# VectorE's residual ahead of the other tile's statistics, and a new order of rounding where the projections end

## The diff under test

In VectorE's order, step 24 loses the low part of the fifth group's outputs, which now comes in step 25, right after that step's o_t. In GpSimd's order, step 24 takes wo_lo of the second chunk ahead of the split of the last keys. After the pipeline, VectorE takes the first half of tile 0's residual before, no longer after, the first half of tile 1's statistics.

```diff
--- before.py
+++ after.py
@@ -1074,6 +1074,8 @@
                 biased(1)
                 if m >= QK_DONE and m - 3 < HEADS:
                     add_outputs()
+                if m == QK_DONE + 1:
+                    low_outputs((m - 6) // HPG)
                 for t in range(SLOTS):
                     if (m - 3 - t) % HPG == HPG - 1 and 0 < m - 3 - t < HEADS - 1:
                         invert_sums((m - 3 - t) // HPG, t)
@@ -1084,7 +1086,7 @@
                         at = (slice(None), slice(PT_START[i], PT_START[i] + WIDTH[i] // P), slice(None))
                         nc.vector.tensor_tensor(pt_lo[n % 2][at], tr_bank[i][:, 0:WIDTH[i]].rearrange("p (j q) -> p j q", q=P),
                                                 pt_hi[n % 2][at].bitcast(F32), ALU.subtract).then_inc(pt_lo_ready, 1)
-                if m > 5 and (m - 5) % HPG == HPG - 1:
+                if m > 5 and (m - 5) % HPG == HPG - 1 and m != QK_DONE:
                     low_outputs((m - 5) // HPG)
                 v = (m - V2_FIRST) * V2_STEP
                 if 0 <= v < TT * VP and (v + V2_STEP) % VP == 0:
@@ -1132,8 +1134,8 @@
 
             attention_stats(0, 0)
             attention_root(0, attention_stats(0, 1))
+            residual(0, 0)
             attention_stats(1, 0)
-            residual(0, 0)
             attention_root(1, attention_stats(1, 1))
             residual(0, 1)
             for h in range(OH):
@@ -1312,16 +1314,21 @@
             for m in range(LAST):
                 g, hh = divmod(m, HPG)
                 item = (m + QK_LEAD) // ITEM_STEPS - 1
+                c = m - QK_DONE + WO_EARLY - 1
+
+                def low_wo():
+                    pool.wait_ge(wo_hi_ready, c + 1)
+                    nc.gpsimd.tensor_tensor(wo_lo[:, c, :], wo_raw[:, c, :], wo_hi[c][:].bitcast(F32), ALU.subtract).then_inc(wo_lo_ready, 1)
+
+                if m == QK_DONE:
+                    low_wo()
                 if m > 0 and m % ITEM_STEPS == 0:
                     if item < 2 * GROUPS:
                         split_qk(item)
                     if item - 1 + RING < 2 * GROUPS:
                         split_wqk(item - 1 + RING)
-                c = m - QK_DONE + WO_EARLY - 1
-                if 0 <= c < KC:
-
-                    pool.wait_ge(wo_hi_ready, c + 1)
-                    nc.gpsimd.tensor_tensor(wo_lo[:, c, :], wo_raw[:, c, :], wo_hi[c][:].bitcast(F32), ALU.subtract).then_inc(wo_lo_ready, 1)
+                if 0 <= c < KC and m != QK_DONE:
+                    low_wo()
                 if m - 4 > 0 and (m - 4) % HPG == HPG - 1:
 
                     og = (m - 4) // HPG
```

## The program it belongs to

```python
x = x + _layernorm(attn(_layernorm(x)))
x = x + _layernorm(ffn(_layernorm(x)))

def attn(x):                       # x: (4, 512, 1024)
    q, k, v = split(x @ w_qkv.T + b_qkv)                # 32 heads of 32
    scores = q @ k.T * scale + alibi                    # causal mask
    return softmax(scores) @ v @ w_out.T + b_out

def ffn(x):                        # 2752 inner channels, int32 weights
    return (silu(x @ w_gate.T * s_gate) * (x @ w_up.T * s_up)) @ w_down.T * s_down
```

## Where the time went without the edit

| | before |
|---|---|
| time, median of 3 runs | 354.63 us (354.25 to 379.46) |
| the profiled execution's own time | 355.99 us |
| its span on the slowest core (core 5) | 353.9 us (the 8 cores: 351.4 to 353.9) |
| mean granted TensorE clock of the cores | 0.990 to 0.997 of full speed |
| TensorE busy (core 5) | 337.2 us, 95% of the span |
| VectorE busy | 243.9 us, 69% |
| ScalarE busy | 213.1 us, 60% |
| GpSimd busy | 137.1 us, 39% |
| chain of waits: TensorE / VectorE / ScalarE / GpSimd | 84% / 6% / 2% / 2% |

### One profiled run, no edit

How to read it: one execution, slowest core, us unless ns; L and a number is a source line. 1 busy time by engine, 2 the same in 40 slices (tenths; PEclk the granted TensorE clock), 3 DMA queues, 4 the chain that set the end, 5 groups by cost and what they waited for, 6 DMA issues and landing times.

```text
span 353.9 us, 6173 instructions; the slowest of 8 cores (351.4 to 353.9 us)
## 1 busy us (share of the span) xinstructions
PE 337.2 (95%) x2154; PEld 300.4 (85%) x2154; DVE 243.9 (69%) x451; ACT 213.1 (60%) x369; POOL 137.1 (39%) x125
## 2 busy tenths in 40 slices
PE   6899999999999999999989999899999999999992
PEld 5778888888898888898768887899999999999981
DVE  2676144446566656777788857999988686778656
ACT  1613154466566656777979867668777566666322
POOL 3376869735366552769868413300000000000002
PEclk9899999999999999999999999999999999999998
DMA  6993486967354353779799342999999999830003
GB/s 193 325 315 126 134 208 195 193 199 193 105 146 140 128 172 105 195 238 179 184 261 324 129 162 82 308 309 334 343 350 333 350 359 317 301 122 2 0 5 123
DMA packets 25133, 72.44 MB, mean 205 GB/s; under 512 B 3413, under 2 KB 8549, under 8 KB 22406
## 3 DMA queue, kind: packets, MB, share of 16 engines
q1 hardware_dynamic: 25098, 71.99, 66.3%
HBM read 64.64 MB, written 7.42 MB: 204 GB/s over the span
## 4 chain that ended last, share of the span: by engine, by line
PE 84%; DVE 6%; issue 3%; ACT 2%; POOL 2%; DMA 2%; SPq 0%; DVEq 0%; POOLq 0%; ACTq 0%
PE bank L656 23%; PE bank L469 19%; PE bank L445 12%; PE bank L693 10%; PE bank L609 7%; PE bank L590 6%; PE bank L582 3%; PE bank L532 3%; DMA x_ident<-in_x 2%; DVE bn L921 1%; PE bank L478 1%; POOL rstd L1251 1%; DVE probs L1055 1%; DVE res L1198 1%; ACT pt_hi L802 1%
## 5 line engine op out<-in xcount | busy, mean ns | idle before, releaser
L1251 POOL TENSOR_TENSOR rstd<-var_eps,neg_half 128x1 f32<-128x1 f32 x10 | 5.8, 576 | 134.9 <-DVE var_eps L924 123.5
L1085 DVE TENSOR_TENSOR pt_lo<-bank,pt_hi 128x256 fp32r<-128x256 f32 x64 | 35.8, 559 | 28.0 <-ACT pt_hi L802 26.3
L1016 DVE TENSOR_REDUCE w_max<-gu_raw 128x1 f32<-128x1024 int32 (+1 forms) x44 | 52.0, 1187 | 0.0
L819 ACT ACTIVATE gu_hi<-gu_raw 128x1024 fp32r<-128x1024 int32 (+1 forms) x44 | 45.2, 1034 | 7.4 <-DMA gu_raw<-in_w_gu 7.1
L656 PE MATMUL bank<-yt_hi,gu_hi 128*128 128x256 f32 x344 | 48.2, 283 | 0.3 <-ACT yt_hi L831 0.3
L656 PE MATMUL bank<-yt_lo,gu_hi 128*128 128x256 f32 x344 | 48.3, 283 | 0.0
L795 ACT ACTIVATE probs<-probs,neg_max 128x256 f32<-128x256 f32 x64 | 38.8, 615 | 15.1 <-DVE neg_max L1055 14.1
L656 PEld LDWEIGHTS bank<-yt_hi,gu_hi 128*128 128x128 f32 x344 | 45.5, 191 | 2.1 <-issue 0.6
L1055 DVE CUSTOM_DVE_ANT_0 probs<-bank,mask 128x256 f32<-128x256 f32 x64 | 34.5, 553 | 15.0 <-PE bank L582 14.5
L656 PEld LDWEIGHTS bank<-yt_lo,gu_hi 128*128 128x128 f32 x344 | 44.3, 192 | 0.0
L1278 POOL TENSOR_TENSOR w_lo<-w_raw,w_hi 128x1024 fp32r<-128x1024 f32 x16 | 38.5, 2408 | 1.3
(11 more groups left out here) (115 smaller groups left out, 669.6 us busy)
## 6 DMA issues: line engine op xcount, KB each, us to landing
gu_raw<-in_w_gu SPq DMA_DIRECT2D x21, 1024.0 KB, 11.5
wd_raw<-in_w_down SPq DMA_DIRECT2D x22, 512.0 KB, 12.4
w_raw<-in_w_qk SPq DMA_DIRECT2D x16, 512.0 KB, 4.9
k_stack<-qk_dram SPq DMA_DIRECT2D x24, 256.0 KB, 5.5
wv_raw<-in_w_v SPq DMA_DIRECT2D x8, 512.0 KB, 11.5
qk_dram<-qk_parts SPq DMA_DIRECT2D x16, 256.0 KB, 2.6
wo_raw<-in_w_out SPq DMA_DIRECT2D x8, 512.0 KB, 6.5
q_stack<-qk_dram SPq DMA_DIRECT2D x24, 128.0 KB
```

Of the source, the lines that this page charges most:

```text
L819: nc.scalar.activation(gu_hi[j % GU_RING][at], gu_raw[n][at], ACT.Copy).then_inc(gu_hi_ready, 1)
L1016: nc.vector.tensor_reduce(w_max[:, 3 * j + w:3 * j + w + 1], src, AX.XY if w < 2 else AX.X, ALU.max, apply_absolute_value=True).then_inc(s ...
L1085: nc.vector.tensor_tensor(pt_lo[n % 2][at], tr_bank[i][:, 0:WIDTH[i]].rearrange("p (j q) -> p j q", q=P), pt_hi[n % 2][at].bitcast(F32), A ...
```

## A guess before measuring

TensorE was taken as the engine the others hold up in two short stretches. Gains of 1.06 + 0.37 - 0.2 + 0.2, or 1.4 us, took 354.6 to 353.2 us, range 352.5 to 354.6.

## Measured

The edit hardly moved the run time (-0.3%).

| | before | after |
|---|---|---|
| median time of the comparison, 16 runs each | 355.19 us | 353.85 us |
| ratio, 95% interval | | 0.997 (0.9957 to 0.9982) |
| span of the slowest core, profiled execution | 353.9 us | 351.6 us |
| lowest span of the eight cores | 351.4 us | 349.9 us |
| TensorE / VectorE busy on the slowest core | 337.2 / 243.9 us | 336.4 / 242.6 us |

The change made the kernel 0.3% faster, or about 1.1 us (0.6 to 1.5 us by the interval). Four of the 16 executions of the kernel before took 379 to 393 us, in a state in which cores of one die show a lower granted clock; they are in its median, and the ratio leaves them out.

The account below looks back on a forecast made before the run.

Parts of the forecast that it names:

- The sum: Over the whole kernel: 1.06 + 0.37 - 0.2 + 0.2, or 1.4 us gained, 354.6 to 353.2 us.
- The idle times of 1.06 us (for o_t) and 0.37 us (for wo_lo) go.: Step where the projections end: TensorE's waits for o_t and wo_lo both vanish, 1.43 us on cores like 0.
- o_lo was long because GpSimd's instruction held it.: Same step, core 5: VectorE's o_lo took 2.24 us, its shortest 0.474, read as held by GpSimd's wo_lo.
- In the next step o_lo may be held again and cost 0.2 us.: Between o_t and pt_lo of the next step: o_lo may meet a wo_lo and delay pt_lo, 0.2 us off.
- The residual started in idle time brings 0.2 us.: Second tile's layer norm: residual started in 0.3 us of idle VectorE brings the root and all behind forward 0.2 us.
- Both gains reach the end, as what follows is TensorE alone.: After both stretches: the following product with the weights is TensorE alone, so both gains count in the 1.4 us sum.
- the strongest way to the other side: Last group's scores wait for k_stack behind the later split and o_lo blocks pt_lo: 0.6 us lost, 355.2 us; no own chance.

## Looking back

### Why the prediction was right in its time and not in its sum

**The main cause.** The change takes 2.0 us of waiting off TensorE's path on every core between step 24 of attention and the inner layer, and the slowest core keeps about half, because TensorE now reaches step 28, the scores of the last four heads, before their keys are back from DRAM. I measure this by one stretch of TensorE, from the first bias product of the output projection in step 24 to the first product of the inner layer: 52.3 to 52.5 us on seven cores before, 50.3 to 50.4 us after the change on the four that never waited for these keys, 51.4 to 51.6 us on three that idled 0.86 to 1.06 us for them. The time fell by the factor 0.997 (0.9957 to 0.9982), about 1.1 us. With the last keys' load made early (they were not stored, and older ones were read in their place), so that no core waits for it, the same change had the factor 0.9946 (0.9928 to 0.9964) and the stretch was 50.3 to 50.4 us on all eight cores; the kernel before with the same early load had 0.9997 (0.9987 to 1.0007), so before the change this load cost nothing that can be measured. In the profiled execution the two slowest cores, both at 351.6 us, are among the three that idled for the keys; the other five, of which one idled 0.17 us, took 349.9 to 350.2 us.

**The forecast of 353.2 us in 352.5 to 354.6, within 2%.** The median is 353.85 us, inside the range and in the forecast direction. The sum said 1.4 us of gain. A core that does not wait for the keys gains 2.0 and the slowest core 1.1, so it is by luck that the sum is near the measured time: two errors offset each other.

**The idle times of 1.06 us (for o_t) and 0.37 us (for wo_lo) go.** Right, and undersized. Step 24 became 1.82 us shorter on core 0 (3.97 us instead of 5.79), where the recorded idle times add up to 1.43. The idle column understates what a wait costs. It counts from the end of the last product's record, 0.39 us after that product's start, while in a full stream the next one starts 0.23 us after it: 0.16 us more for each wait. Also, the first product behind the wait for wo_lo took 0.47 us instead of 0.39.

**o_lo was long because GpSimd's instruction held it.** Shown. The same instruction of VectorE, which reads two tiles of SBUF, took 2.24 us beside a GpSimd subtraction that had just begun, 1.77 beside one that had begun 0.94 us before, 1.10 with GpSimd's order changed alone, so that it met a shorter one (1.27 us), and 0.57 with GpSimd's order put back, when it came near the boundary of two. Each time it ended 0.2 to 0.3 us behind the end of GpSimd's instruction. VectorE's pt_lo, which reads PSUM and one tile of SBUF, was not stretched beside the same work of GpSimd (1.18 us for two; over the whole kernel before one takes 0.56). The Trainium skill, "SBUF — State Buffer", section "SBUF: two separate sides", has the rule: VectorE and GpSimd share a port pair as an exclusive lock, and a VectorE operation with two SBUF inputs blocks until a GpSimd one that reads SBUF and began first is done. The traces agree with it by these four durations and by pt_lo's.

**In the next step o_lo may be held again and cost 0.2 us.** Right in kind, and half of what it cost: step 25 grew by 0.41 us on core 0. That is also why GpSimd's part of the change brought nothing that shows beside VectorE's. With GpSimd's order put back, TensorE waited 0.37 us for wo_lo again, but o_lo slipped between two subtractions and step 25 shrank to 3.24 us; the one core that did not wait for keys then took 50.16 us for the stretch, against 50.31 to 50.40 with the whole change. The factor of that kernel, 0.9978 (0.9962 to 0.9994), can't be told from the 0.997 of the whole change.

**The residual started in idle time brings 0.2 us.** Right. Alone it took the stretch to 52.10 to 52.20 us, 0.24 us less than on the seven cores before, and TensorE's wait for VectorE from 1.18 to 0.94 us. The factor of the kernel with this part alone was 0.9988 (0.9977 to 1.0).

**Both gains reach the end, as what follows is TensorE alone.** This is the step that failed. It looked at the products that follow, and left out of the sum, as a term of nothing, the load of the last keys that the scores of step 28 wait for. On the three cores that waited for it, this gave back 1.0 to 1.3 us (idle times of 0.86 to 1.06 us). The forecast named this wait as the strongest way to the other side, with the later split of the keys behind a wo_lo of 2.45 us as the reason. The wait came. But the store of the keys' high part was issued only 1.15 us later than before, and the wait does not need that reason: with GpSimd's order put back, six cores still idled 0.65 to 2.12 us for the keys, three of them with the store as early as before. TensorE being 1.6 us earlier at step 28 is enough (14.9 us into the stretch instead of 16.5, on cores without the wait). Whether the later split adds to the wait is open: the landing varied too much from core to core in these runs to say.

**What stays open.** Why the store and reload of the same keys takes such different times. With the load issued ahead of a 512 KB weight load the factor was 0.995 (0.9934 to 0.9965), which can't be told from 0.997, and six cores did not wait, but one idled 2.60 us. Scores can be held up at other steps too: the slowest core of the kernel before had idled 0.86 us ahead of those of step 24, and no run took that away. Traffic of the other cores is a guess that no run isolated.

### What to carry to other kernels

When idle time is taken off one engine, list what that engine will read next and when it lands: the next load needs slack as large as the gain, on the slowest core and not on the median one. On several cores a wait that strikes some of them at random counts almost whole, as the slowest core sets the time. And when an instruction is long because another engine holds its port, moving it pays by what waits for it at the new place; compare that place with the other engine's instruction boundaries too.

### What the runs showed of the hardware

- A held VectorE instruction gets its turn between two GpSimd instructions that stand back to back: o_lo took 0.57 us in the middle of three wo_lo that GpSimd ran in 7.29 us without a pause.
- The keys go to DRAM and back, in pieces of 256 KB. From the issue of the store of their high part to the issue of the first load that waits for its landing, it took 2.2 us on one core of the changed kernel and 4.5 us on another, and 6.5 us on the slowest core of the run with GpSimd's order put back.
- An idle time of TensorE of 0.86 us cost 1.03 us from value product to value product, and 1.43 us in two waits cost 1.82 us, because in a full stream a product starts before the record of the last one has ended.
- With the load of k_stack ahead of a weight load, one core idled 2.60 us; behind it the granted clock fell to 0.50 of full speed for about 3 us, and the stretch grew by 3.9 us. In another run an idle time of 2.12 us left the clock at 1.00.
